# Table values of the two mixtures' blocks, loaded with and without comparing them with their bounds

**Profiler page.** The page is one execution under the profiler, slowest core; times in us unless marked ns, Lnnn a source line. Parts: engine busy times, 40 slices in busy tenths (PEclk is TensorE's granted clock), DMA queues, the critical chain, the costliest instruction groups (busy, mean ns, idle before and its releaser), DMA issues.

```text
span 3443.2 us, 86048 instructions
## 1 busy us (share of the span) xinstructions
PE 2879.4 (84%) x27299; PEld 2272.9 (66%) x27299; DVE 2349.3 (68%) x6546; ACT 1831.0 (53%) x5347; POOL 1603.7 (47%) x1907
## 2 busy tenths in 40 slices
PE   4999979999999999947739998999965565699992
PEld 3666669999999999936626666666653333576671
DVE  6787756877777777756675665889875555544446
ACT  3555568778778778724524443455543231355551
POOL 2222143454554554345523332666636766566662
PEclk8999989999999999979968998899977777899996
DMA  7000000000000000032240000000011111333337
GB/s 205 14 12 12 7 10 6 6 16 15 14 14 13 15 14 11 15 104 76 76 127 2 0 0 11 22 22 24 18 56 49 48 47 51 90 86 86 87 85 266
DMA packets 183678, 157.81 MB, mean 46 GB/s; under 512 B 40944, under 2 KB 159168, under 8 KB 183232
## 3 DMA queue, kind: packets, MB, share of 16 engines
q1 hardware_dynamic: 158016, 101.54, 10.8%
q0 software_dynamic: 25344, 52.35, 4.7%
HBM read 89.79 MB, written 64.01 MB: 45 GB/s over the span
## 4 chain that ended last, share of the span: by engine, by line
PE 68%; DVE 16%; issue 7%; DMA 2%; ACT 2%; POOL 2%; DVEq 2%; SPq 1%; ACTq 0%; POOLq 0%
PE PS L636 6%; PE PS L605 6%; PE PS L1719 6%; PE PS L1735 5%; PE PS L614 3%; PE PS L203 3%; PE PS L227 3%; PE PS L213 2%; PE PS L941 2%; PE PS L1727 2%; PE PS L178 2%; PE PS L593 2%; PE PS L971 2%; PE PS L1713 2%; PE PS L955 2%
## 5 line engine op out<-in xcount | busy, mean ns | idle before, releaser
L1812 POOL DMA_INDIRECT moe_results<-moe_Y,moe_target x408 | 393.4, 964 | 303.1 <-ACT moe_Y L1803 120.3
L1515 POOL DMA_INDIRECT moe_slots<-moe_rows,moe_where x384 | 380.1, 990 | 189.5 <-issue 110.2
L689 ACT ACTIVATE cross_E<-PS,cross_neg_top 128x128 f32<-128x128 f32 x1024 | 362.0, 373 | 30.2 <-DVE cross_neg_top L749 29.8
L743 DVE TENSOR_REDUCE cross_top<-PS 128x4 f32<-128x512 f32 x256 | 176.8, 691 | 191.7 <-PE PS L605 190.0
L1719 PE MATMUL PS<-moe_expert_w,moe_xT 128*128 x816 | 290.8, 439 | 0.0
L295 ACT ACTIVATE l_E<-l_E 128x512 f32<-128x512 f32 x256 | 161.5, 631 | 233.7 <-DVE l_E L358 232.0
L1735 PE MATMUL PS<-moe_expert_w,moe_HT 128*128 x1632 | 260.8, 282 | 26.2 <-DVE moe_HT L1775 26.1
L636 PE MATMUL PS<-cross_B,cross_CT 128*128 128x128 f32 x2048 | 271.6, 276 | 12.1 <-DVE X L771 12.1
L636 PEld LDWEIGHTS PS<-cross_B,cross_CT 128*128 128x128 f32 x2048 | 260.4, 191 | 28.6 <-issue 13.6
L605 PE MATMUL PS<-cross_KVT,cross_QA 128*128 128x128 f32 x2048 | 271.6, 276 | 3.9 <-ACT cross_E L689 3.2
L454 POOL TENSOR_TENSOR l_K_own<-l_K,own 128x512 f32<-128x512 f32 x128 | 132.2, 1039 | 265.8 <-ACT l_K L285 184.6
(11 more groups left out here) (335 smaller groups left out, 7951.6 us busy)
## 6 DMA issues: line engine op xcount, KB each, us to landing
moe_XS<-moe_slots SPq DMA_DIRECT2D x408, 65.0 KB, 1.9
moe_expert_w<-moe_results SPq DMA_DIRECT2D x16, 1024.0 KB, 9.7
moe_expert_w<-moe_results SPq DMA_DIRECT2D x16, 512.0 KB, 4.8
moe_results<-moe_Y,moe_target POOLq DMA_INDIRECT x408, 2.2
moe_slots<-moe_rows,moe_where POOLq DMA_INDIRECT x384, 2.3
craw<-in_ctx SPq DMA_DIRECT2D x32, 128.0 KB, 2.7
cross_C<-in_ctx SPq DMA_DIRECT2D x64, 64.0 KB, 2.3
l_cn<-in_ctx SPq DMA_DIRECT2D x16, 256.0 KB, 2.8
```

Of the source, the lines that this page charges most:

```text
L689: act.activation(E[:, u % E_RING, part], PS[:, S_BANK + u % 2, part], ACT.Exp, scale=SCALE, bias=neg_top[:, u % 2, p:p + 1], accum_out=tot ...
L743: dve.tensor_reduce(out=top[:, u % 2, :], in_=by_head(PS[:, S_BANK + u % 2, :]), axis=AX.X, op=ALU.max)\
L1515: pool.indirect_dma_start(out=rows_dram[:, :], out_offset=bass.IndirectOffsetOnAxis(ap=where[:, g % ROWS_RING, j, k:k + 1], axis=0), in_=r ...
L1812: pool.indirect_dma_start(out=y_dram[:, :], out_offset=bass.IndirectOffsetOnAxis(ap=target[:, x % Y_RING:x % Y_RING + 1], axis=0), in_=Y[: ...
```

**Starting point.**

| what | value |
|---|---|
| median of 3 runs | 3443.82 us (3439.39 to 3446.66) |
| profiled execution, its own time | 3444.95 us |
| its span in the profile | 3443.2 us |
| TensorE matmul busy | 2879.4 us, 84% |
| VectorE busy | 2349.3 us, 68% |
| ScalarE busy | 1831.0 us, 53% |
| GpSimd busy | 1603.7 us, 47% |
| blocks of the first mixture, 1504 to 1748 us: matmul, VectorE, GpSimd busy; granted clock | 182.22, 149.25, 123.49 us of 244; 0.98 |
| blocks of the second mixture, 2943 to 3374 us: the same | 389.70, 210.40, 256.18 us of 431; 0.98 |

**Computes.**

```python
x = x + _L0_attn_ref(_layernorm(x), ...)
x = x + _L0_xattn_ref(ctx_1024, _layernorm(x), ...)
x = x + _L0_ffn_ref(_layernorm(x), ...)       # 8 experts, top 2
x = x + _L1_attn_ref(_layernorm(x), ...)
x = x + _L1_xattn_ref(_layernorm(x), ctx_1024, ctx_1024, ...)
x = x + _L1_ffn_ref(_layernorm(x), ...)       # 16 experts, top 4, and a shared one

# L0: tokens sorted by expert into buf, then for each expert
h = gelu(einsum('ecd,edf->ecf', buf, w1) + b1[:, None, :])     # 128 -> 256
eo = einsum('ecf,efd->ecd', h, w2) + b2[:, None, :]            # 256 -> 128
# L1
act = silu(einsum('th,eih->tei', x, gate_proj)) * einsum('th,eih->tei', x, up_proj)   # 176 wide
y = einsum('tei,ehi,te->th', act, down_proj, combine_w)
```

**Change tried.** The load of four table values gets one more argument. With it no instructions are made that compare each loaded value with 0 and `last`.

```diff
     AT_ONCE = 4
+    TABLE_BOUND = "made of counts of E - 1 comparisons and of the block's number"
 
     def read_at(at, engine, table, b, last):
 
         if b % AT_ONCE == 0 and exists(b):
             values = nc.values_load_multi_w_load_instructions(table[0:1, b:b + AT_ONCE], engines=[engine],
-                                                              min_val=0, max_val=last)[1]
+                                                              min_val=0, max_val=last,
+                                                              skip_runtime_bounds_check_because=TABLE_BOUND)[1]
             at.update(zip(range(b, b + AT_ONCE), values))
```

**After the run.** Faster: a run takes 3.2% less time than it did.

| | before | after |
|---|---|---|
| median | 3445.24 us (3439.39 to 3447.23, 4 runs) | 3334.61 us (3330.01 to 3338.11, 4 runs) |
| ratio | | 0.9681 (95% interval 0.9663 to 0.9698) |
| profiled execution, its span | 3444.95, 3443.2 us | 3330.01, 3328.2 us |
| instructions | 86048 | 84144 |
| TensorE matmul busy | 2879.4 us | 2838.8 us |

The kernel became 110.6 us faster by the medians. The profiled execution after was the fastest of its four, so the two spans differ by a little more, 115.0 us.

The account below looks back on a forecast made before the run. The prediction took TensorE's in-order queue, held by register comparisons, to bound both mixtures' blocks, with VectorE's reading also stalling the first. Gains of 46 us in each took 3443.8 to 3352 us, 8 times in 10 between 3332 and 3380.

Parts of the forecast that it names:

- TensorE's queue sets the second mixture's pace: Second mixture, 272 blocks: TensorE carries the chain, its in-order queue holding matmuls behind register instructions; about 0.69 us lost per group.
- the load which remains would be hidden: Both mixtures, TensorE's queue: the remaining 0.33 us load is less than the lead by which the queue already hides work.
- 0.68 us for each of 68 groups of four blocks: Second mixture: gain per group from dropping comparisons and asserts, from a 0.50 us gap and a slower matmul; 46 us.
- a little more: Second mixture: further loss in the matmuls after the first one behind the gap, beyond about 0.69 us; given no size.
- 1.35 us for each of 34 groups: First mixture: gain per group as TensorE's waits behind its own reading and VectorE's lose their comparisons; 46 us.
- VectorE's own work, or the stores: First mixture: VectorE's work nearly sets the pace; VectorE or indirect stores as next limit could take back half the gain.
- SyncE brings nothing: Both mixtures: SyncE loads ahead and has slack, so removing its comparisons gains nothing.
- the way to the other side: Both stretches: denser matmuls get a lower clock, 572 us of TensorE work grow by a fifth, near 3465 us; slower 0.02.

**Why the prediction was right, and which terms were too small.**

What set the time. Dropping the comparisons of table values made the kernel 110.6 us faster (3445.24 to 3334.61 us), because four of them stood in a row in the instruction queues of TensorE and VectorE, right behind the load of their values, and together they were longer than the queue could hide. At TensorE load and comparisons together are 0.33 + 4 x (0.148 + 0.018) = 0.99 us, with the pauses between them 1.4 us from the start of the load to the last assert (3042.0 to 3043.4 us in the trace before), and TensorE then stood idle for 0.50 us. This was shown from two sides. With all comparisons kept but one made in each block's step instead of four at once, the kernel took 3337.63 us and its second mixture's blocks 375.4 us, against 374.8 with no comparisons and 429.8 before; there the queue hid even a load and one comparison in a row, 0.50 us. And with the load alone left at its place, TensorE had no wait between 3000 and 3200 us. In the first mixture spreading the comparisons saved 43.2 us of the 51.8 that dropping them saved, so there bunching is most of the cost and not all of it.

The Trainium skill describes the mechanism in "Perfetto Trace Analysis", section "Sequencer Loop": the sequencer pushes engine instructions into a queue, where they wait, and executes control instructions itself. The trace agrees: the matmuls go on through a 0.33 us load and stop in the middle of the load and comparisons that follow each other.

Point by point:

- The prediction said that TensorE's queue sets the second mixture's pace. Right. With the comparisons left out on TensorE alone that mixture's blocks took 374.5 us, the same as with none anywhere.
- It said that the load which remains would be hidden. Right: in the second mixture TensorE waited 0.3 us in all, and in the first its matmuls waited for row loads (11.3 us) and hardly for anything else (0.2 us). The Trainium skill, "DMA: Bandwidth & Descriptors", section "Latency and other measured facts", gives a `tensor_load` a floor of about 600 ns; here one of four values takes 333 ns at TensorE, and the measurement decides.
- It sized the second mixture at 0.68 us for each of 68 groups of four blocks, 46 us. The term was too small: the stretch became 55.0 us shorter, 0.81 per group. The idle gap was counted rightly (0.50 us; 34.3 us of idle time went). The matmuls behind the gap were not: they were counted at 0.19 us, the first transpose's excess, and at nothing for what the text named as "a little more", and they gave 20.7 us, 0.30 per group. The start of one group to the start of the next, 6.30 us, less four blocks without a gap, 5.47 us, would have shown the whole loss: 0.82 us.
- It sized the first mixture at 1.35 us for each of 34 groups, 46 us, from the durations of TensorE's and VectorE's comparisons. Measured were 51.8, or 1.52 per group, and two errors partly cancel in that. The two waits per group were the right ones: with TensorE's comparisons left out alone the stretch became 31.4 us shorter, with VectorE's left out as well another 11.2. But both waits went whole, 53.8 us or 1.58 per group, and the matmul rows gave 8.9 us more; then a wait for row loads that the sum held nothing for took 11.3 us back.
- It named VectorE's own work, or the stores, as what would then limit the first mixture. That step missed: TensorE's waits there are now for row loads (9.9 us between 1535 and 1700 us, where it had none before). In the chain of waits such a load is released by ScalarE's last operation on an earlier block, which frees the buffer for the rows.
- It said that SyncE brings nothing. Right by itself: with SyncE's comparisons alone left out, the ratio to before was 1.0002 (0.9982 to 1.0023). With the other two engines' gone it missed: the chain in the first mixture then runs through SyncE's comparisons for 10.0 us, and that stretch took 197.8 us with them and 188.6 without, one execution each. The medians, 3336.03 and 3334.61 us, do not separate the two kernels, so the size stays open.
- It named as the way to the other side a lower granted clock for denser matmuls. It did not come: the granted clock was 0.99 in both stretches, before and after, the level of 2.4 GHz.

The predicted time, 3352 us, was 17 us too high, with 92 us counted for the blocks and 106.8 measured in them. The measured 3334.61 us lies 2.6 us inside the range of 3332 to 3380, while executions of this kernel went from 3330.01 to 3338.11 us: that it fell inside is partly luck.

**What to carry to other kernels.**

Register work in an engine's queue was free here as long as it fitted, block by block, into the queue's lead. So before removing it, look whether it only stands too close together: four checks spread over four blocks, and kept, gave 3337.63 us against 3334.61 with none. Where blocks are short, look again, since in the first mixture 8.6 us stayed. Size such a loss by the distance from one marked instruction to the same one a period later, less the same distance where nothing intervenes, not by the idle gap alone. And when two engines each have such a burst, count each from its own wait: here VectorE's came into view as a separate wait of 0.80 us. Then ask what the faster blocks will wait for next: here it was the row loads.

**What the runs showed of the hardware that was not expected.**

A comparison with its bounds is one fused register instruction and one assert: 146 to 152 ns and 18 ns on TensorE and SyncE, 186 to 190 ns and 23 ns on VectorE, with pauses of about 0.03 us between them.

A gap on TensorE costs more than its idle time. After a gap of 0.50 us the chain has 0.30 us for the transpose instead of 0.11, and 0.53 for the down projection instead of 0.45; the group of four blocks took 0.82 us more in all. The transpose itself hardly became slower: by the profile its median duration is 0.27 us before and after the change. Between other matmuls most of that overlaps with the matmul ahead of it; after a gap nothing is there to overlap with.

And once the first mixture's blocks took 1.39 us on average instead of 1.77 (188.6 and 240.4 us over 136), its row loads began to come late. The chain of waits after has single ones of 3.65 us, where before the row loads took 1.8 to 3.2 us, median 1.9, to land; between such waits the blocks are 1.21 us apart. Why single loads take so long is not shown. One of 3.45 us also stands in the chain of the kernel with only SyncE's comparisons left out, whose blocks were as slow as before.

```profile
1569.02 0.39 ACT moe_Y L1805
...
1569.62 3.65 DMA moe_XS<-moe_slots
...
1643.52 0.11 PE PS L1715
...
1644.73 0.11 PE PS L1715
```
